# Scores from two rounded halves in four row bands, and the value product in pieces of 256 columns

## The chip, the cores and the metric

The kernel runs on all 8 cores of one Trainium2 chip, each core in its own copy of the program with its own data. The time is device microseconds of the slowest core. Three runs of the kernel before gave 685.66, 689.06 and 689.79 us, a median of 689.06 us.

## The reference

Two transformer layers over 2048 tokens of width 128, with 16 heads of 8 dimensions. The first layer is causal attention and a feed-forward block with ternary weights:

```
qkv = x @ Wqkv + bqkv
scores = einsum('bthd,bshd->bhts', q, k / sqrt(8)) + causal mask
context = einsum('bhts,bshd->bthd', softmax(scores), v)
out = context @ Wout + bout
h = bitlinear(x, w_fc) + gate * low rank ; y = bitlinear(relu(h)**2, w_proj)
```

The second layer has a linear attention, a second causal softmax attention with rotary embedding (16 heads of 8), and a mixture of 8 experts of which each token takes 2. Results stay in float32; a product of float32 operands on TensorE takes several passes over its columns.

## The kernel before, in words

Every core computes the whole first layer for all 2048 tokens (four chunks of 512). In the second layer a core holds 256 query tokens of its own (every eighth token) against all keys. Then come the experts for these 256 tokens.

**Operands of the scores.** Queries and keys are split into three bf16 parts. Six products of parts make one float32-like score, so one head needs 6 x 8 = 48 rows of the array (`SCORE_ROWS`), and two more rows carry the negative row maximum (`SHIFT_ROWS`). Two heads stand side by side, in rows 0 to 63 and 64 to 127. The parts are made by ScalarE (L195, L200) and VectorE (L271, L275), written to DRAM by SyncE's queue (L94) and read back in the order of rows (L102), for each chunk of queries and of keys. In the second layer the same is done at L1339, L1436, L1441, L94 and L102. The maxima of a job (four heads of one chunk of queries) are turned (L815), copied (L1021) and brought by two DMAs (L772) into the operand's last rows.

**A job.** First pass: L799 makes raw scores with queries on the partitions, L809 adds the mask, and VectorE takes row maxima of 1024 columns at a time (L996) from two slots of two PSUM banks. Second pass: L857 makes the transposed, shifted scores of one head (one key tile of 128 by up to 512 queries) in one of three banks, ScalarE takes the exponential (L928), GpSimd clears the corner of a diagonal tile (L960), and L879 multiplies the probabilities of four heads with the values: four float32 products of 9 output columns, side by side in the array's column groups, up to 512 columns wide. ScalarE moves the sums out (L949), L820 turns and L1025, L1027 normalise them; L825, L1032, L842 and L1049 make the output of a chunk. There are 16 jobs in the first layer and 4 in the second. In the second layer a bank of the second pass holds two heads of up to 256 columns, so one exponential does both.

**The order** of all this is made before the build by a planner (`Plan`), which steps a model clock (`Clock`) through the choices maximum, scores, product, network and special, and takes one by rules. TensorE, ScalarE and VectorE run their parts of that one list. The feed-forward block (L890 up, L896 down, 16 of each) is put between. Each layer has a front of its own before the list begins: projections, splits and staging.

## Time and profile before

| | us |
|---|---|
| median of 3 runs | 689.06 |
| the profiled execution, whole | 687.06 |
| its span, slowest core (core 6) | 685.2 |
| first maximum of layer 1 begins | 35.3 |
| first shifted score of layer 1 | 93.3 |
| last maximum of layer 1 done | 430.9 |
| second layer begins | 485.5 |
| first maximum, first shifted score there | 542.2, 569.2 |
| experts begin | 643.6 |

The stretches of the table are those of the view by stretch. In it the granted clock stands as a share of 2.4 GHz, as a mean over the stretch. Matmuls overlap and their ends are modelled, so a busy TensorE there may still be waiting.

### The profile page before, as it was taken

Reading aid. Unit: us, or ns where it says so; the run is one execution under the profiler, and the core shown is the slowest. Engines: PE = TensorE matmul, PEld = TensorE weight load, DVE = VectorE, ACT = ScalarE, POOL = GpSimd, SP = SyncE. Lnnn points to the kernel's source line nnn. Section 1 sums busy time; section 2 is a strip of 40 time slices with the busy share of each in tenths; the row PEclk is TensorE's granted clock in tenths of the full one; section 3 lists DMA queues with packets and bytes.
Section 4 is the critical chain, followed back from the end, with each engine's and each line's share of the span. In section 5 each row is a group of like instructions: output and inputs, shape, how many; then the busy total and the mean of one; then the engine's idle time right before and its main releaser. Section 6 shows DMA issues by size and latency. Waiting matters only on the chain. (4 is left out here: it accounts for less than half of the span.)

```text
span 685.2 us, 12665 instructions; the slowest of 8 cores (672.0 to 685.2 us)
## 1 busy us (share of the span) xinstructions
PE 596.9 (87%) x4978; PEld 260.6 (38%) x4978; DVE 506.6 (74%) x780; ACT 403.0 (59%) x911; POOL 122.3 (18%) x167
## 2 busy tenths in 40 slices
PE   4679889999999999999999999989775249999698
PEld 1424432323222333232333344424644004456497
DVE  5778799899999988988888888551485267991254
ACT  3512158788877877888887787554135004665342
POOL 3764220101010011010011112243553000000000
PEclk9968799999999999999999999956998556999699
DMA  5995700000000000000000000000559950000000
GB/s 134 263 238 119 148 1 1 2 1 1 1 2 1 1 1 2 1 2 2 2 1 1 2 3 2 2 1 0 174 115 226 273 128 2 2 4 2 1 1 9
DMA packets 35540, 32.11 MB, mean 47 GB/s; under 512 B 7156, under 2 KB 33924, under 8 KB 35220
## 3 DMA queue, kind: packets, MB, share of 16 engines
q1 hardware_dynamic: 31560, 26.05, 15.8%
q10 hardware_dynamic: 3920, 5.24, 2.6%
q8 instruction: 40, 0.66, 0.4%
q14 instruction: 20, 0.16, 0.1%
HBM read 21.17 MB, written 9.96 MB: 45 GB/s over the span
## 5 line engine op out<-in xcount | busy, mean ns | idle before, releaser
L996 DVE TENSOR_REDUCE a_part_max<-psum 128x2 f32<-128x1024 f32 (+3 forms) x336 | 379.2, 1170 | 60.7 <-PE psum L809 36.6
L928 ACT ACTIVATE a_probs<-psum 128x512 f32<-128x512 f32 (+8 forms) x768 | 335.1, 521 | 137.2 <-PE psum L857 73.9
L879 PE MATMUL psum<-a_probs,values 128*9 128x512 f32 (+15 forms) x1792 | 180.9, 479 | 2.1 <-POOL a_probs L960 1.7
L857 PE MATMUL psum<-qs,ks 50*128 50x512 bf16 (+3 forms) x640 | 166.6, 362 | 6.4 <-ACT a_probs L928 3.8
L799 PE MATMUL psum<-ks,qs 48*128 48x512 bf16 (+3 forms) x640 | 135.8, 359 | 10.6 <-DVE a_part_max L996 6.4
L857 PEld LDWEIGHTS psum<-qs,ks 50*128 50x128 bf16 x640 | 45.8, 94 | 159.3 <-ACT a_probs L928 139.3
L960 POOL TENSOR_SCALAR_AFFINE_SELECT a_probs<-a_probs 128x512 f32<-128x512 f32 x64 | 40.8, 638 | 330.1 <-ACT a_probs L928 329.7
L799 PEld LDWEIGHTS psum<-ks,qs 48*128 48x128 bf16 x640 | 35.6, 94 | 52.7 <-DVE a_part_max L996 32.4
L879 PEld LDWEIGHTS psum<-a_probs,values 128*9 128x9 f32 x1792 | 27.4, 89 | 56.6 <-issue 40.5
L799 PE MATMUL psum<-ks,qs_own 48*128 48x512 bf16 x96 | 24.2, 472 | 27.8 <-issue 15.6
L809 PE MATMUL psum<-future,rows 64*128 64x128 bf16 (+2 forms) x384 | 36.2, 218 | 0.0
L1025 DVE RECIPROCAL a_rden<-psum 128x16 f32<-128x16 f32 (+1 forms) x20 | 4.9, 247 | 37.2 <-PE psum L820 37.1
L809 PEld LDWEIGHTS psum<-future,rows 64*128 64x128 bf16 x384 | 25.6, 96 | 8.3 <-issue 0.5
L938 ACT ACTIVATE hidden<-psum 128x512 f32<-128x512 f32 x16 | 9.6, 597 | 29.6 <-PE psum L890 29.6
L857 PE MATMUL psum<-qs_own,ks 50*128 50x256 bf16 (+15 forms) x256 | 25.7, 235 | 0.0
L820 PEld LDWEIGHTS psum<-ident,a_ctx_rows 128*128 128x128 f32 x144 | 19.7, 210 | 12.4 <-DVE a_part_max L996 8.0
L820 PE MATMUL psum<-ident,a_ctx_rows 128*128 128x36 f32 x144 | 21.7, 298 | 1.4 <-ACT a_ctx_rows L949 1.1
L890 PE MATMUL psum<-cols,fcT 128*128 128x512 f32 x32 | 22.6, 796 | 0.0
L943 ACT COPY a_down_out<-psum 128x128 f32<-128x128 f32 x16 | 4.2, 265 | 30.1 <-PE psum L896 30.1
L896 PE MATMUL psum<-projT,hidden 128*128 128x128 f32 x128 | 21.0, 319 | 1.0 <-DVE x L1049 0.8
L1622 ACT ACTIVATE moe_silu<-psum 128x256 f32<-128x256 f32 x24 | 9.0, 383 | 20.1 <-PE psum L1603 14.3
L1627 POOL TENSOR_SCALAR n_var<-n_var 128x2 f32<-128x2 f32 x1 | 0.2, 219 | 115.0 <-DVE n_var L1672 115.0
(206 smaller groups left out, 561.9 us busy)
## 6 DMA issues: line engine op xcount, KB each, us to landing
ks<-parts SPq DMA_DIRECT2D x16, 384.0 KB, 8.1
parts<-a_probs SPq DMA_DIRECT2D x8, 384.0 KB, 3.1
qs<-parts SPq DMA_DIRECT2D x8, 384.0 KB, 6.1
parts<-a_probs SPq DMA_DIRECT2D x8, 256.0 KB, 3.6
gates<-in_tables SPq DMA_DIRECT2D x1, 2048.0 KB, 9.7
parts<-parts SPq DMA_DIRECT2D x4, 384.0 KB, 5.5
gates<-in_wg ACTq DMA_DIRECT2D x1, 1536.0 KB, 12.5
ups<-in_wu ACTq DMA_DIRECT2D x1, 1536.0 KB, 18.5
```

Of the source, the lines that this page charges most:

```text
L799: ins = pe.matmul(ps[:, bank + half, m * w:(m + 1) * w], qs[rows(half, False), cq, 2 * j + pr, i * P:(i + 1) * P], ks[rows(half, False), 2 ...
L809: ins = pe.matmul(ps[:, bank + half, 0:len(prs) * w].rearrange("p (m w) -> p m w", w=w)[:, :, masked + after:], c["rows64"][these, part], ...
L820: ins = pe.matmul(ps[:, bank, i * HR:(i + 1) * HR], ctx_rows[:, n % 2, i * P:(i + 1) * P], heads_of_rows, start=True, stop=True)
L857: ins = pe.matmul(bank[:, m, skip:W], ks[rows(half, True), 2 * j + pr, t * P:(t + 1) * P], qs[rows(half, True), cq, 2 * j + pr, skip:W], s ...
L879: ins = pe.matmul(ps[32 * g:32 * g + D + 1, O0, skip:W], values[:, t, HQ * j + g, :], probs[:, k % RING, g % 2, g // 2, skip:W], start=(t ...
L890: ins = pe.matmul(ps[:, bank_of(b), :], fcT[:, what * P:(what + 1) * P], cols[:, n * CH:(n + 1) * CH], start=True, stop=True)
L896: ins = pe.matmul(ps[:, bank_of(b), 0:P], relu[:, g, what * P:(what + 1) * P], projT[:, g, :], start=(g == 0), stop=(g == G - 1))
L928: act.activation(probs[:, k % RING, half, prs[0]:prs[-1] + 1, skip:W], ps[:, bank_of(b), :].rearrange("p (h q) -> p h q", h=HB)[:, :, skip:W],
L938: act.activation(relu[:, g, :], ps[:, bank_of(e), :], ACT.Relu).then_inc(exped, 1)
L960: pool.affine_select(out=corner, in_=corner, compare_op=ALU.is_ge, fill=0.0, base=0, pattern=[[0, 2], [0, 2], [1, masked]], channel_multip ...
L996: dve.tensor_reduce(part_max[live, b, :, kc].rearrange("p (h m i) -> p h m i", h=2, m=2)[:, :, prs[0]:prs[-1] + 1, i], ps[live, bank:bank ...
L1622: act.activation(silu[:, u % G, :], ps[:, u % G, 0:OWN], ACT.Silu).then_inc(silued, 1)
```

## The change

Queries and keys are rounded to float32r (a float32 with a shorter mantissa) as a high and a low half. Three products of halves make a score, so a head needs 3 x 8 = 24 rows, plus the two rows of the maximum, and four heads stand side by side in bands of 32 rows (`BAND`). The halves are spread to their rows by TensorE itself, with a 0/1 table (`place`, L88 and L89), and moved out by ScalarE. The trips through DRAM are gone in both layers. The negative maxima come into the operand in the same way: an identity product of the operand plus four products of the maxima (L919, L921), copied back by ScalarE (L969), in place of L815, L1021 and the two DMAs.

The value product of a group of more than 511 columns is two products of 256. Row maxima are now taken two heads at a time, also on the diagonal. In the second layer a bank holds one head, so there are 256 exponentials where there were 128. The value bias moved out of the values into the output bias. In the first layer the columns, projections, placings and values are entries of the planner's list, whose rules were replaced by a search that keeps the best partial orders.

```diff
-SCORE_ROWS = PRODUCTS * D
-SHIFT_ROWS = 2
+GROUPS, BAND = 4, P // 4
+PRODUCT_ROWS, SHIFT_ROWS = 3 * D, 2
+def placed(pe, target, place, high, low, y, band):
+    rows = slice(BAND * band, BAND * (band + 1))
+    pe.matmul(target, place[rows, 2 * y, :], high[rows], start=True, stop=False)
+    return pe.matmul(target, place[rows, 2 * y + 1, :], low[rows], start=False, stop=True)
...
-def stage_parts(sp, rows_of, parts_dram, chunk, staged):
-    by_half = parts_dram.rearrange("(a b d) r t -> b (d r) a t", b=2, d=D)
-    for half in range(2):
-        sp.dma_start(rows_of(half, slice(64 * half, 64 * half + SCORE_ROWS), chunk), by_half[half]).then_inc(staged, 16)
...
+    def project_high(act, bank, u):
+        act.activation(high[:, u % HELD, :], ps[:, bank, :], ACT.Identity, bias=bias_of(u)).then_inc(high_made, 1)
+    def project_low(dve, bank, u):
+        dve.wait_ge(high_made, u + 1)
+        return dve.scalar_tensor_tensor(out=low[:, u % HELD, :], in0=ps[:, bank, :], scalar=bias_of(u), in1=high[:, u % HELD, :],
+                                        op0=ALU.add, op1=ALU.subtract)
...
-                        for half in range(2):
-                            ins = pe.matmul(ps[:, bank + half, m * w:(m + 1) * w],
-                                            qs[rows(half, False), cq, 2 * j + pr, i * P:(i + 1) * P],
-                                            ks[rows(half, False), 2 * j + pr, kc * CH:kc * CH + w],
+                        for half in range(2):
+                            band = rows(2 * pr + half, PRODUCT_ROWS)
+                            ins = pe.matmul(ps[:, bank + half, begin:begin + w], qs[band, cq, j, i * P:(i + 1) * P],
+                                            ks[band, j, kc * CH:kc * CH + w],
...
-                    ins = pe.matmul(bank[:, m, skip:W], ks[rows(half, True), 2 * j + pr, t * P:(t + 1) * P],
-                                    qs[rows(half, True), cq, 2 * j + pr, skip:W],
+                band = rows(s, PRODUCT_ROWS + SHIFT_ROWS)
+                ins = pe.matmul(ps[:, bank_of(b), skip:W], ks[band, j, t * P:(t + 1) * P], qs[band, cq, j, skip:W],
...
-                    ins = pe.matmul(ps[32 * g:32 * g + D + 1, O0, skip:W], values[:, t, HQ * j + g, :],
-                                    probs[:, k % RING, g % 2, g // 2, skip:W], start=(t == 0), stop=(k == plan.last[n]),
+                    ins = pe.matmul(ps[32 * g:32 * g + D + 1, O0, low:high], values[:, t, HQ * j + g, :],
+                                    probs[:, k % RING, g, low:high], start=(t == low == 0), stop=(k == plan.last[n]),
...
+                if kind == "turn":
+                    pe.matmul(ps[:, bank_of(b), 0:W], identr[:], qs[:, cq, j, :], start=True, stop=False, skip_group_check=True)
+                    for i in range(TQ):
+                        ins = pe.matmul(ps[:, bank_of(b), i * P:(i + 1) * P], max_parts[:, n % 2, i, :], identr[:],
+                                        start=False, stop=True, skip_group_check=True)
...
-                    for half in range(2):
-                        row = 64 * half + SCORE_ROWS
-                        sp.dma_start(qs[row:row + SHIFT_ROWS, cq, 2 * j:2 * j + 2, :].rearrange("o b q -> o (b q)"),
-                                     max_rows[half * R:(half + 1) * R, n % 2, :]).then_inc(max_loaded[n % 2], 16)
...
-        def part(u, y):
-            source, ready, done = ((flat, added, part0), (rest, rested, part1))[y]
+        def place_move(u):
+            for band in range(GROUPS):
+                act.wait_ge(place_made, GROUPS * u + band + 1)
```

Three places of the list are those on which the prediction rests. First, SyncE's queue in the first layer before the maxima, where keys and queries came back in rows. Before:

```order
L162 DMA ks<-in_ones 2x16384 x2
L94 DMA parts<-a_probs 128x3x512
L94 DMA parts<-a_probs 128x2x512
L94 DMA parts<-a_probs 128x512
L94 DMA parts<-a_probs 128x3x512
L94 DMA parts<-a_probs 128x2x512
L94 DMA parts<-a_probs 128x512
L102 DMA qs<-parts 48x8x512 x2
```

And of the change, on TensorE's queue at its start (`p_high`, `p_low` are the halves; the target is a bank of the ring):

```order
L247 MATMUL psum<-ident,xn 128x128 x4
L295 MATMUL psum<-cols,wqkv 128x512
L295 MATMUL psum<-cols,p_wk 128x512
L88 MATMUL psum<-p_high,place 128x512
L89 MATMUL psum<-p_low,place 128x512
L88 MATMUL psum<-p_high,place 128x512
L89 MATMUL psum<-p_low,place 128x512
L247 MATMUL psum<-ident,xn 128x128 x4
L810 MATMUL psum<-ks,qs 128x256 x2
```

The writes and reads of DRAM are gone; the maxima (L810) follow on the placings of the first band (of 32 placings of two products each in this layer). The queue before the first shifted score keeps 72 products of maxima (before 76), and 6 up and 4 down units of the feed-forward block (before 12 and 9).

Second, TensorE's queue in the middle of the first jobs. Before, at the entry to a cycle of three scores, four maxima, one score and a value product, which then repeats:

```order
L857 MATMUL psum<-qs,ks 128x512 x2
L799 MATMUL psum<-ks,qs 128x512 x2
L857 MATMUL psum<-qs,ks 128x512
L879 MATMUL psum<-a_probs,values 9x512 x4
L857 MATMUL psum<-qs,ks 128x512 x3
L799 MATMUL psum<-ks,qs 128x512 x4
```

And of the change:

```order
L893 MATMUL psum<-a_probs,values 9x256 x4
L870 MATMUL psum<-qs,ks 128x512
L810 MATMUL psum<-ks,qs 128x512 x2
L870 MATMUL psum<-qs,ks 128x512
L893 MATMUL psum<-a_probs,values 9x256 x4
L870 MATMUL psum<-qs,ks 128x512 x2
L810 MATMUL psum<-ks,qs 128x512 x2
L903 MATMUL psum<-cols,fcT 128x512
L810 MATMUL psum<-ks,qs 128x512 x2
L870 MATMUL psum<-qs,ks 128x512 x2
L893 MATMUL psum<-a_probs,values 9x256 x4
```

Half a value product (four heads, 256 columns) now stands between each maximum with two scores, and units of the feed-forward block (L903, L909) stand in this stretch: 10 up and 8 down between the first shifted score and the last maximum, where there were 3 down. Over the layer the queue enters a run of value products 207 times, before 157.

Third, the end of the first layer on TensorE's queue. Before:

```order
L890 MATMUL psum<-cols,fcT 128x512
L820 MATMUL psum<-ident,a_ctx_rows 128x36 x4
L890 MATMUL psum<-cols,fcT 128x512
L825 MATMUL psum<-ident,a_ctx_tok 128x128 x4
L890 MATMUL psum<-cols,fcT 128x512
L842 MATMUL psum<-wo,a_ctx_cols 128x128 x4
L896 MATMUL psum<-projT,hidden 128x128 x16
```

And of the change:

```order
L893 MATMUL psum<-a_probs,values 9x256 x4
L893 MATMUL psum<-a_probs,values 9x128 x4
L831 MATMUL psum<-ident,a_ctx_rows 128x36 x4
L836 MATMUL psum<-ident,a_ctx_tok 128x128 x4
L854 MATMUL psum<-wo,a_ctx_cols 128x128 x4
```

The last chunk's four up and four down units no longer stand behind the last job; the ups are before the last maximum and the downs between the scores of the last jobs.

## Rows read from the trace of the kernel before

**Rows 1.** The page of the kernel before: the span, and busy time of each engine.

```profile
span 685.2 us, 12665 instructions; the slowest of 8 cores (672.0 to 685.2 us)
...
PE 596.9 (87%) x4978; PEld 260.6 (38%) x4978; DVE 506.6 (74%) x780; ACT 403.0 (59%) x911; POOL 122.3 (18%) x167
```

**Rows 2.** Busy time by stretch (us from the span's start; the second row names the columns).

```profile
core 6: us, PE busy (x) PEld busy (x) DVE busy (x) ACT busy (x) POOL busy (x), PEclk, DMA share, GB/s
0.00:35.30 35.30, 18.82 (x68) 10.50 (x70) 22.07 (x70) 16.19 (x27) 20.80 (x32) 0.95 0.78 202
35.30:93.30 58.00, 48.01 (x223) 22.99 (x223) 46.53 (x50) 9.55 (x21) 27.00 (x27) 0.76 0.66 143
93.30:430.90 337.60, 329.83 (x2771) 108.60 (x2774) 302.73 (x338) 274.26 (x594) 32.24 (x52) 0.99 0.01 2
430.90:485.50 54.60, 49.12 (x317) 20.67 (x309) 18.24 (x84) 27.36 (x74) 19.66 (x30) 0.72 0.01 1
485.50:542.20 56.70, 31.47 (x158) 24.22 (x159) 32.23 (x88) 17.60 (x34) 20.98 (x25) 0.83 0.77 202
542.20:569.20 27.00, 14.36 (x57) 2.56 (x58) 18.18 (x20) 0.00 (x0) 0.00 (x0) 0.50 0.59 156
569.20:643.60 74.40, 70.55 (x1197) 39.78 (x1194) 46.89 (x67) 44.38 (x132) 0.00 (x0) 0.91 0.01 2
643.60:685.20 41.60, 34.71 (x198) 31.27 (x198) 19.77 (x66) 13.62 (x30) 1.63 (x3) 0.90 0.02 4
```

**Rows 3.** The same by stretch, for VectorE's row-maximum reductions (L996) alone.

```profile
35.30:93.30 58.00, 37.27 (x34) 0.76 0.66 143
93.30:430.90 337.60, 285.06 (x256) 0.99 0.01 2
```

**Rows 4.** Timeline at 145 to 150 us (start us, us, engine, line, operation).

```profile
145.30 4.73 DVE L996 TENSOR_REDUCE a_part_max<-psum 128x2 f32<-128x1024 f32 x4
...
147.03 0.39 PE L857 MATMUL psum<-qs,ks 50*128 50x512 bf16 x1
147.03 0.60 PE L799 MATMUL psum<-ks,qs 48*128 48x512 bf16 x2
...
147.45 2.06 ACT L928 ACTIVATE a_probs<-psum 128x512 f32<-128x512 f32 x4 [0.30 <-PE psum L857]
...
148.10 0.39 PE L857 MATMUL psum<-qs,ks 50*128 50x512 bf16 x1
...
148.42 1.05 PE L879 MATMUL psum<-a_probs,values 128*9 128x512 f32 x8
...
149.40 0.39 PE L857 MATMUL psum<-qs,ks 50*128 50x512 bf16 x1
```

**Rows 5.** Who waited for whom, 93.3 to 430.9 us (total us, times, longest).

```profile
PEld psum L857 <- ACT a_probs L928: 125.0, 231, 1.0
```

**Rows 6.** Timeline of the first chunk's way to the projections, 9 to 13 us.

```profile
9.52 0.58 ACT L204 COPY cols<-psum 128x512 f32<-128x512 f32 x1 [6.33 <-PE psum L354]
...
10.25 2.05 PE L362 MATMUL psum<-cols,wqkv 128*128 128x512 f32 x2 [0.77 <-ACT cols L204]
...
12.40 0.69 ACT L195 ACTIVATE p_flat<-psum,bias 128x512 f32<-128x512 f32 x1 [2.19 <-PE psum L362]
```

**Rows 7.** ScalarE's exponentials by shape (busy us, mean ns).

```profile
L928 ACT ACTIVATE a_probs<-psum 128x512 f32<-128x512 f32 x456 | 237.3, 609 | 89.5 <-PE psum L857 47.5 <-PE psum L863 41.6
...
L928 ACT ACTIVATE a_probs<-psum 128x256 f32<-128x256 f32 x72 | 24.0, 397 | 9.7 <-PE psum L857 9.1 <-PE psum L863 0.6
```

**Rows 8.** Timeline at the end of the first layer, TensorE.

```profile
470.68 2.07 PE L890 MATMUL psum<-cols,fcT 128*128 128x512 f32 x2
...
480.46 1.80 PE L896 MATMUL psum<-projT,hidden 128*128 128x128 f32 x14 [0.75 <-DVE x L1049]
```

**Rows 9.** Timeline at the start of the second attention, 528 to 544 us.

```profile
528.87 0.11 DVE L1055 MEMSET a_part_max<- 64x64 f32 x1
...
543.33 2.37 DVE L996 TENSOR_REDUCE a_part_max<-psum 64x2 f32<-64x1024 f32 x2 [14.35 <-PE psum L809]
```

More of the change, by code:

```diff
@@ new lines, in operands, with product_at @@
+    def operands(self, state, n, unit):
+        cq, j = self.jobs[n]
+        return max(state.placed.get((0, cq, j), self.arrives.get(("q", cq), NEVER)),
+                   state.placed.get((1, unit[2], j), self.arrives.get(("k", unit[2]), NEVER)))
+    def product_at(self, state):
+        k, low, high = self.pieces[state.weighed]
+        n, (t, skip, masked) = self.groups[k]
+        at = dict(state.exped)[k]
+        if masked and self.W == CH and low == skip:
+            at = max(state.pool, at) + Clock.CLEAR
+        return max(at, state.moved[1]) if self.start[n] == k else at
```

1304 lines of the change are left out of this document (671 added, 633 removed).

## The prediction

> **What bounds the kernel now.** I began with the page [rows 1]: TensorE is busy 87% of the span, VectorE 74%, ScalarE 59%. A mean over stages says little, so I read busy time by stretch [rows 2]. The longest stretch, first shifted score to last maximum of layer 1, is 337.6 us: VectorE works 302.7 of them, 285.1 in row maxima alone [rows 3], ScalarE 274.3, TensorE "busy" 329.8. Which of them sets the pace is read from the timeline [rows 4]: a cycle runs from the score at 147.03 to that at 149.40, 2.37 us, and two reductions of 4.73 / 4 = 1.18 us make 2.37. So VectorE sets the steady pace and TensorE's busy time holds waits inside. The waits [rows 5] say that scores wait 125.0 us for exponentials that free their bank, 231 times: the ring of three banks is full. VectorE is idle 35 us of the stretch.
>
> Outside it time goes to waits for data. Until 35.3 us no maximum runs, and the DMA engines are busy 0.78; between 35.3 and 93.3 VectorE works 46.5 of 58.0. From 485.5 to 569.2 DMA is again busy (0.77, 0.59), ScalarE almost idle [rows 2]. The end of layer 1, 430.9 to 485.5, is feed-forward work at a mean clock of 0.72.
>
> The profiled execution took 687.06 us, 1.9 more than its span; the median of the runs is 2.0 above it.
>
> **1. Start to first shifted score (now 93.3 [rows 2]).** Removed: writing parts to DRAM and reading them back. The way to the first maximum becomes columns 0.58, projection 2.05 for two, high half 0.69 [rows 6], low half (taken as 0.69 too), a placing of two products at one pass, and its move 0.69. From 9.52 that gives 9.52 + 0.58 + 2.05 + 0.69 + 0.69 + about 1 + 0.69 = 15.2; the projection is divided over banks of a ring and the normalisation of the chunk shares ScalarE and VectorE, for which I add 4: first maximum at 19, not 35.3. But this start isn't a chain, it is VectorE's work: 72 products of maxima stand before the first score where 76 did, so reductions 37.3 [rows 3] x 72 / 76 = 35.3, six low halves 4.1, and what the stretch held beside reductions (46.5 - 37.3 = 9.2, of which about 8 stays): 47.5. At today's share of busy time, 46.5 / 58.0 = 0.80, it takes 59.4. First score at 19 + 59 = 78: **-15**. Bounds: VectorE never idle, -26; at 0.7 (ScalarE now makes each placing's move, and VectorE waits for it) -5. SyncE's queue loses those transfers and nothing stands behind them.
>
> **2. First score to last maximum (337.6).** VectorE's reductions stay 285. ScalarE gets 16 turn copies of 0.58 = 9 and perhaps 6 of moved feed-forward work: 274 + 15 = 289, still under 338. TensorE:
> - Value products of full width are two runs of 256 columns. Columns streamed are unchanged, but the array goes from row-tiled scores to value products and back 50 times more. The price of going over: value product at 148.42 to next score 149.40 is 0.98, its columns at four passes are 4 x 0.21 = 0.84 (0.21 = 0.60 - 0.39, two maxima against one score [rows 4]), so 0.13 after it; the score at 148.10 to the product at 148.42 is 0.32 against 0.21, 0.10 before it. 50 x 0.23 = +11.5.
> - 15 feed-forward units moved in, 0.86 each (2.07 for two less the latency [rows 8]) = +13; turns +5.
> - Masks in more and narrower pieces, on about 90 diagonal units: +5 to +10.
> - Four bands where two halves were: eight streams of 512 columns per group of four heads (four scores, four maxima) take 4 x 0.21 = 0.86 now, half of that if four always ran together. But scores go out one or two at a time, as banks come free [rows 5], and four maxima are taken two by two. I take a third of the possible: 136 full groups x 0.43 = 59, a third is **-20**.
> Sum on TensorE: 11.5 + 13 + 5 + 8 - 20 = +17. VectorE and the ring hide part (35 us of its idle time are there), the rest of its waits shift with it: **+10**, bounds -25 (bands fully used, then VectorE's 302.7 is the floor) and +30.
> On the first of these: that leaving a product costs 0.13 and entering it 0.10 is the trace's. The Trainium skill says the same in kind (TensorEngine Tiling (Array Packing), Key Properties: changing the tiling mode drains TensorE) and it speaks against this change, which changes mode more often; the trace agrees with 0.23 us per product run. Without that rule the term would be zero and the sum 11.5 lower.
>
> The price of a rounded (float32r) matmul is in no row. Nearest on one side is bf16, 0.21 us per 512 columns [rows 4]; on the other float32, 0.84 by the same working. I take one pass, 0.21: both halves are rounded by ScalarE and VectorE when they are written, and no partial products of a wide mantissa remain, which makes it nearer to the bf16 row. Two passes is a rival.
>
> **3. End of layer 1 (54.6).** The last chunk's four up and four down units stood here: 2.07 for two at 470.68, and 1.80 for the fourteen records at 480.46 [rows 8], with squares and waits between them from 470.68 to 485.5, 14.8 us in all. The normalisation, flip and projection stay, with the first unit of a chunk waiting for them, and I let 7 us of the 14.8 stay as waits for them: **-8** (-12 to 0).
>
> **4. Start of layer 2 to its first score (now 485.5 to 569.2).** At 528.87 VectorE clears its maxima and then waits 14.35 us until 543.33 [rows 9], for rows that go through DRAM. The first score is at 569.2, 40.3 after 528.9, as the negative maxima take the same way. Now: twelve maxima units of 2.37 / 2 = 1.18 [rows 9] = 14.2, a turn and its copy about 3, and placings' moves, which partly take the time before: twenty on ScalarE, 16 of 0.58 and 4 of 0.4 = 11, less the parts' casts that go, +5. 22 after 528.9, at 551: **-18** (-22; -6 if the half-clock of 0.50 here stretches the products as well).
>
> **5. Attention of layer 2 (74.4).** A bank holds one head: 256 exponentials of up to 256 columns where 128 of two heads were. Slope (609 - 397) / 256 = 0.83 ns per column [rows 7], so 609 - 425 = 184 ns are fixed; back to back they are 2.06 / 4 = 515 apart [rows 4], so 94 of it overlaps and 90 are paid: 128 x 0.09 = 11.5, on a ScalarE with 44.4 of 74.4 busy. TensorE holds three heads ahead and not six: **+4** (-8 to +12).
>
> **6. Experts (41.6):** untouched, 0.
>
> Sum: -15 + 10 - 8 - 18 + 4 = -27. Profiled 660, and 662 for the median.
>
> **Rivals.** One per cent of 689 is 7 us, about what a measurement can tell from no change.
> - *A: the bands really run side by side.* Then the long stretch is VectorE's: 302.7 / 0.97 = 312, and some feed-forward work, 315 in place of my 348: 662 - 33 is 629, range 612 to 640. For it: scores and maxima now differ in bands, and two maxima plus two scores can be at once in the array. Against: the full ring [rows 5]. Chance 0.15. The Trainium skill (TensorE: Matmul & The Clock Gate, Packing small matmuls) gives 3.07 times for four row tiles of 512 columns; by that the saving would be 136 x 0.86 x (1 - 1 / 3.07) = 79, an estimate from its figure, in place of my 20, and no row here shows four bands.
> - *B: the start is not shorter.* ScalarE's placing moves (32 of 0.58 = 19 us, where DMA did the work) come between exponentials and the start stays near 90, and the long stretch grows to 355: terms 1 and 2 become -3 and +17, the sum -8 and the time 681 (675 to 697). For it: VectorE's low halves wait for ScalarE's high halves, in one line. Against: ScalarE works only 9.6 us between 35.3 and 93.3 [rows 2], so it has room. Chance 0.13.
> - *C, slower: a rounded matmul takes two passes.* 0.43 per 512 columns; eight streams per group then cost 0.86 more on 160 groups less what the bands hide. Counted at 0.6 per full group, 136 x 0.6 = 82 on a TensorE with no slack: 662 + 73 is 735 (710 to 760). It passes the time of before when a group costs 27 / 136 = 0.2 us more, from about 1.5 passes. Against: nothing but the working above. Chance 0.09.
> - *D, slower: the clock.* The granted clock is 0.99 in the long stretch but 0.50 from 542.2 to 569.2 and 0.72 at the layer's end [rows 2], where TensorE works less. With narrower bands and waits between, part of the long stretch could fall to half speed. If 80 us of it ran at 1.2 GHz with TensorE the bound, 80 x 0.6 = 48: 710 (695 to 740). Over the time of before it takes some 45 us at half clock. Chance 0.11.
> - That the change does not do what it says I hold for excluded in the orders of instructions; only its prices are open.
>
> The forecast keeps 0.52, with 640 to 680 as its own range. Range of all: A's lower end and most of D's: 625 to 712. Faster by over 1% (under 682): 0.52 + A's 0.15 + 0.05 of B = 0.72. Within 1%: 0.06 of B and 0.03 of the low ends of C and D, 0.09. Slower: 0.17 of C and D and 0.02 of B, 0.19.
>
> **What would show it.** First shifted score at 78, not before 67 or after 88. A maximum with its score starting less than 0.21 us apart in four bands would carry A; the same records 0.43 apart carry C. Value runs of 256 columns with gaps of 0.1 each side carry the +11.5. Long stretch 348, with a clock of 0.95 or more; under 0.9 is D. Last maximum to layer 2: 47. First maximum of layer 2 at most 5 us after VectorE is ready, first score 22 after. ScalarE has 896 exponentials, mean of those with 256 columns near 400. I am wrong above all if the bands save more than a third, if the first stretch fills VectorE better than 80%, or if the price of float32r is not one pass.

## The result, and the profile after

The changed kernel took 810.55 us (median of four runs, 809.23 to 813.52), the kernel before 688.96 in the same comparison: a ratio of 1.179, 95% interval 1.173 to 1.185. Forecast were 662 us, range 625 to 712. It is slower by 18%. In some executions the cores of one die show a lower granted clock than the others and the time is some per cent longer; the ratios are of executions without this, the medians of all.

The page of the profiled execution (813.52 us whole), span and busy time by engine:

```profile
span 811.8 us, 15872 instructions; the slowest of 8 cores (785.0 to 811.8 us)
...
PE 748.7 (92%) x6500; PEld 417.2 (51%) x6500; DVE 494.9 (61%) x771; ACT 456.3 (56%) x1101; POOL 121.6 (15%) x169
```

Against [rows 1] VectorE does about the same work (495 us, before 507), ScalarE some more (456, before 403), and TensorE is busy 749 us, before 597. Busy time by stretch, cut at the same events as [rows 2], columns as there (granted clock third from the end):

```profile
0.00:21.80 21.80, 8.26 (x16) 3.61 (x16) 10.94 (x51) 5.64 (x9) 7.80 (x18) 1.00 0.48 131
21.80:98.30 76.50, 71.49 (x310) 41.75 (x311) 45.55 (x52) 31.29 (x56) 30.55 (x30) 1.00 0.00 1
98.30:503.00 404.70, 401.17 (x4151) 191.75 (x4151) 307.44 (x354) 295.80 (x627) 45.09 (x67) 0.86 0.01 2
503.00:552.10 49.10, 45.25 (x316) 25.92 (x308) 17.97 (x83) 24.48 (x67) 15.14 (x26) 0.72 0.00 1
552.10:618.90 66.80, 49.58 (x198) 33.97 (x198) 26.23 (x78) 25.22 (x46) 18.83 (x24) 0.72 0.22 58
618.90:638.50 19.60, 13.67 (x65) 5.24 (x65) 17.72 (x22) 2.04 (x5) 2.53 (x2) 0.61 0.73 220
638.50:771.00 132.50, 123.06 (x1259) 82.64 (x1259) 50.26 (x72) 59.67 (x265) 1.08 (x3) 0.53 0.02 5
771.00:811.80 40.80, 36.25 (x198) 32.32 (x198) 18.77 (x60) 12.15 (x28) 0.55 (x1) 0.88 0.01 4
```

| stretch | before | after | change | forecast |
|---|---|---|---|---|
| start to first shifted score | 93.3 | 98.3 | +5.0 | -15 |
| to last maximum of layer 1 | 337.6 | 404.7 | +67.1 | +10 |
| end of layer 1 | 54.6 | 49.1 | -5.5 | -8 |
| layer 2 to its first score | 83.7 | 86.4 | +2.7 | -18 |
| attention of layer 2 and its output | 74.4 | 132.5 | +58.1 | +4 |
| experts | 41.6 | 40.8 | -0.8 | 0 |

Two stretches hold nearly the whole loss. In both the granted clock is lower: 0.86 in the long stretch where it was 0.99 [rows 2], 0.53 in the attention of layer 2 where it was 0.91. One level of the clock is 1.2 GHz (0.50), the other 2.4: of 404.7 us, (1 - 0.86) / 0.5 = 28% were at 1.2 GHz, of the attention of layer 2 94%.

What a group costs at 1.2 GHz is read from the timeline of TensorE's matmuls (start us, us, line):

```profile
127.38 0.79 PE L870 MATMUL psum<-qs,ks 26*128 26x512 f32 x1
127.39 0.80 PE L810 MATMUL psum<-ks,qs 24*128 24x512 f32 x2
127.39 0.79 PE L870 MATMUL psum<-qs,ks 26*128 26x512 f32 x1
128.11 1.04 PE L893 MATMUL psum<-a_probs,values 128*9 128x256 f32 x8
129.08 0.79 PE L870 MATMUL psum<-qs,ks 26*128 26x512 f32 x1
```

Two scores and two maxima run side by side in the four bands, all in 0.80 us, and half a value product follows. 127.38 to 129.08 is 1.70 us for half a group, 3.40 for a whole one, and VectorE needs 2.37 [rows 4]. So TensorE sets the pace here, with no gap in its record, and the clock stays low until 135 us. At 2.4 GHz:

```profile
152.45 0.51 PE L870 MATMUL psum<-qs,ks 26*128 26x512 f32 x2
152.45 0.50 PE L810 MATMUL psum<-ks,qs 24*128 24x512 f32 x2
...
153.68 0.49 PE L870 MATMUL psum<-qs,ks 26*128 26x512 f32 x1 [0.24 <-ACT a_probs L957]
```

Four matmuls are done in 0.51 us, and a lone one takes 0.49, where a lone one of bf16 took 0.39 [rows 4]. The bands do run side by side. The Trainium skill (TensorE: Matmul & The Clock Gate, Packing small matmuls) gives 3.07 times for four row tiles. The trace agrees in kind: four take 0.51 us together, where four lone durations are 4 x 0.49 = 1.96, 3.8 times as much. In a stream that is not packed they would overlap in part (0.49 + 3 x 0.21 = 1.12, an estimate with the 0.21 of [rows 4]), and the gain is 2.2 times. This was rival A's mechanism, and it did not bring the stretch below the 337.6 us of before.

By the column of the granted clock this core is at 1.2 GHz from 98 to 135 us, 251 to 271, 357 to 380, 391 to 404 and 456 to 476, 113 us in all. The first of its rises, in three stretches one after the other, and the unit of the feed-forward block that stands in the middle one:

```profile
129.20:132.60 3.40, 3.40 (x28) 0.84 (x28) 2.42 (x3) 2.17 (x5) 0.00 (x0) 0.50 0.00 0
132.60:136.00 3.40, 3.40 (x24) 2.37 (x28) 1.76 (x3) 1.71 (x5) 0.34 (x1) 0.63 0.02 5
136.00:139.40 3.40, 3.40 (x48) 1.22 (x40) 3.21 (x3) 2.89 (x6) 0.11 (x1) 1.00 0.00 0
```

```profile
112.44 2.07 PE L903 MATMUL psum<-cols,fcT 128*128 128x512 f32 x2
...
133.21 2.06 PE L909 MATMUL psum<-projT,hidden 128*128 128x128 f32 x8
```

Such a unit takes 128 rows. It stood before the rises at 135 and 404 us, but none stood right before the other three, and the units at 112.44 (first line) and 120.28 were followed by no rise. So one such unit is not what raises the clock.

One warning on that column: on this core the page shows 1.00 for the first 95 us, but a float32 product of 512 columns takes 2.04 us there, and such products take 1.12 where the clock is 1.00 (L903 of the bf16 variant below, 149.45 us). Until the first change on record the column reads 1.00. Core 0, whose record begins earlier, has 0.72 for the first 100 us:

```profile
41.58 2.04 PE L295 MATMUL psum<-cols,p_wk 128*128 128x512 f32 x2
```

```profile
0.00:100.00 100.00, 81.56 (x374) 47.03 (x375) 60.30 (x108) 40.62 (x73) 38.35 (x48) 0.72 0.11 29
```

### The profile page after: what moved, and what is told of

It reads as the page before. It is cut to its first block and busy times, and to the rows that moved or that the text cites. A ratio compares the mean times of both kernels' runs of the same rounds, so it can differ in the third digit from the quotient of the medians.

```text
span 811.8 us, 15872 instructions; the slowest of 8 cores (785.0 to 811.8 us)
## 1 busy us (share of the span) xinstructions
PE 748.7 (92%) x6500; PEld 417.2 (51%) x6500; DVE 494.9 (61%) x771; ACT 456.3 (56%) x1101; POOL 121.6 (15%) x169
## 5 line engine op out<-in xcount | busy, mean ns | idle before, releaser
L1041 DVE TENSOR_REDUCE a_part_max<-psum 128x2 f32<-128x1024 f32 (+2 forms) x368 | 384.7, 1082 | 138.1 <-PE psum L822 73.0
L957 ACT ACTIVATE a_probs<-psum 128x512 f32<-128x512 f32 (+17 forms) x896 | 352.8, 464 | 158.3 <-PE psum L870 91.2
L893 PE MATMUL psum<-a_probs,values 128*9 128x256 f32 (+6 forms) x2688 | 220.8, 430 | 0.7 <-ACT a_probs L957 0.3
L870 PE MATMUL psum<-qs,ks 26*128 26x512 f32 (+3 forms) x640 | 205.2, 512 | 2.5 <-ACT a_probs L957 1.3
L810 PE MATMUL psum<-ks,qs 24*128 24x512 f32 (+3 forms) x640 | 160.0, 501 | 0.3 <-DVE a_part_max L1041 0.3
L870 PEld LDWEIGHTS psum<-qs,ks 26*128 26x128 f32 x640 | 91.1, 204 | 113.4 <-ACT a_probs L957 82.3
L810 PEld LDWEIGHTS psum<-ks,qs 24*128 24x128 f32 x640 | 68.4, 209 | 32.4 <-issue 16.6
L870 PE MATMUL psum<-qs_own,ks 26*128 26x256 f32 (+15 forms) x256 | 57.6, 461 | 2.6 <-ACT a_probs L957 1.9
L870 PEld LDWEIGHTS psum<-qs_own,ks 26*128 26x128 f32 x256 | 39.7, 283 | 26.1 <-ACT a_probs L957 21.3
L810 PE MATMUL psum<-ks,qs_own 24*128 24x512 f32 x96 | 39.3, 764 | 5.5 <-DVE a_part_max L1041 5.1
L822 PE MATMUL psum<-future,rows 32*128 32x64 bf16 (+5 forms) x768 | 42.9, 235 | 0.0
L810 PEld LDWEIGHTS psum<-ks,qs_own 24*128 24x128 f32 x96 | 17.3, 296 | 14.7 <-DVE a_part_max L1041 12.0
L874 PEld LDWEIGHTS psum<-rows,late_keys 16*128 16x128 bf16 x256 | 21.8, 131 | 2.5 <-issue 1.2
```

The source lines that it names most:

```text
L810: ins = pe.matmul(ps[:, bank + half, begin:begin + w], qs[band, cq, j, i * P:(i + 1) * P], ks[band, j, kc * CH:kc * CH + w], start=(begin ...
L822: ins = pe.matmul(target, c["rows32"][band, part], late, start=False, stop=(part, hidden) == masked[-1], skip_group_check=True)
L870: ins = pe.matmul(ps[:, bank_of(b), skip:W], ks[band, j, t * P:(t + 1) * P], qs[band, cq, j, skip:W], start=True, stop=not (masked and lat ...
L874: ins = pe.matmul(ps[:, bank_of(b), skip:skip + masked], late_keys(band), c["rows32"][band, 0, 0:masked], start=False, stop=True, skip_gro ...
L893: ins = pe.matmul(ps[32 * g:32 * g + D + 1, O0, low:high], values[:, t, HQ * j + g, :], probs[:, k % RING, g, low:high], start=(t == low = ...
L957: act.activation(probs[:, k % RING, s, skip:W], ps[:, bank_of(b), skip:W], ACT.Exp).then_inc(exped, 1)
```

## The experiments

The edits are to the changed kernel unless said. Stretches are from the slowest core unless said; "attention 2" is from the first to the last shifted score of layer 2: 68.0 us at clock 0.94 before, 123.4 at 0.53 in the change. Rows shown are the long stretch and, where there is a second, attention 2 (columns as in [rows 2]). Attention 2 before and in the change:

```profile
569.20:637.20 68.00, 66.93 (x1153) 37.10 (x1151) 45.61 (x63) 43.68 (x129) 0.00 (x0) 0.94 0.01 2
```

```profile
638.50:761.90 123.40, 119.48 (x1239) 80.05 (x1239) 47.89 (x61) 57.50 (x261) 0.00 (x0) 0.53 0.02 5
```

All runs in one table, times and stretches in us. Some of them compute something else and are there for their times alone: with two bands or one, some heads are computed from the operands of another; with 64 rows a score is the sum of two heads'; "before, 16 rows" leaves out two thirds of the products of a score. Where no ratio or range is given the kernel ran once or twice, so only differences of several per cent, or such as all eight cores show, are read.

| | time | long stretch, clock | attention 2, clock |
|---|---|---|---|
| before | 689 | 338, 0.99 | 68, 0.94 |
| change | 811 | 405, 0.86 | 123, 0.53 |
| whole products | 842 | 421, 0.81 | 122, 0.54 |
| scores twice | 954 | 498, 0.77 | 139, 0.54 |
| bf16 | 729 | 353, 0.93 | 105, 0.53 |
| before, halves | 688 | 339, 0.99 | 70, 0.90 |
| two bands | 1005 | 578, 0.60 | 142, 0.52 |
| one band | 1402 | 889, 0.50 | 203, 0.52 |
| 64 rows, masks 32 | 908 | 404, 0.97 | 221, 0.52 |
| same, bf16 | 802 | 364, 0.99 | 170, 0.52 |
| before, 16 rows | 891 | 513, 0.53 | 97, 0.54 |
| wide products | 824 | 408, 0.86 | 125, 0.53 |
| filler in layer 2 | 895, 925 | 398, 0.88 | 207, 0.52 |
| all 64, bf16 | 715 | 350, 1.00 | 88, 0.89 (core 1) |
| all 64, float32r | 770 | 383, 1.00 | 111, 0.76 |
| late network | 820 | 415, 0.86 (clock of core 0) | 122, 0.54 |
| 32 rows | 782 | 371, 0.97 | 122, 0.54 |

### First round: passages, more work, type, width

```diff
-hooks={...}, begin=9000, piece=2 * P)
+hooks={...}, begin=9000)
```

> The changed kernel with the value product of layer 1 in one run of 512 columns again (the order is made anew for it); layer 2 is as in the change. Theory, share of streaming: the granted clock falls because four bands side by side shorten the streams while the passages between scores and value products stay as long, and there are twice as many of them per group. One run of 512 halves the passages, so the clock of the long stretch comes back from 0.86 to 0.95 or more and the stretch from 405 to about 350 us; layer 2 stays at 0.53 and 132 us. Whole time 745 to 765 us. Rival 1, the operands: float32r or 24 and 26 rows of the array hold the clock down whatever the pieces: the stretch stays at 0.86 and 400 us, whole time 805 to 815. Rival 2, the order: more passages cost in time and not in clock: 10 to 20 us less at the same clock.

Measured 841.55 us (ratio to before 1.215, 1.208 to 1.222), slower than the change.

```profile
98.20:518.70 420.50, 415.47 (x3283) 182.58 (x3283) 307.80 (x357) 295.27 (x631) 44.20 (x67) 0.81 0.00 1
```

Neither side had this. The clock fell further (0.81 to 0.82 between 100 and 500 us on all eight cores, in the change 0.84 to 0.92 between 100 and 460) with fewer passages between scores and products, though the order was made anew as well. My theory that the passages keep the clock down fell.

```diff
-ins = pe.matmul(ps[:, bank_of(b), skip:W], ks[band, ...], qs[band, ...], ...)
+for again in range(2):
+    ins = pe.matmul(ps[:, bank_of(b), skip:W], ks[band, ...], qs[band, ...], ...)
```

> The changed kernel with each shifted score computed twice into the same bank, in both layers: 896 more matmuls, same order, same result. Theory, share of streaming: the second stream fills time in which the array had nothing and the clock rises: long stretch at 0.95 or more and 340 to 370 us, attention of layer 2 above 0.8 of full clock and 132 down to 90 to 105 us. Whole time 700 to 740 us, shorter with more work. Rivals (operands of few rows hold the clock down; or TensorE is simply full): the clock stays at 0.86 and 0.53 and the time grows by about 160 x 0.43 x 2 halves at low and half of that at high clock, 50 to 90 us, to 860 or more.

Measured 953.77 us, runs 920 to 986, as the rivals had it: more matmuls of 26 rows bring no clock. The rows are of the slowest core; the other seven have 0.80 to 0.84 between 100 and 590 us.

```profile
94.70:592.40 497.70, 493.23 (x4730) 247.17 (x4725) 312.68 (x354) 302.95 (x627) 45.30 (x67) 0.77 0.01 1
...
747.40:886.40 139.00, 135.54 (x1495) 99.61 (x1496) 48.13 (x61) 59.09 (x261) 0.00 (x0) 0.54 0.01 2
```

```diff
-F32R = mybir.dt.float32r
+F32R = mybir.dt.bfloat16
```

> The changed kernel with every float32r tile (halves, queries, keys, maxima, tables) in bf16, so scores have about 16 bits of mantissa and not 24; instructions and order are the same. Theory, share of streaming: bands are the same, a stream is as long, only what stands before and after it may shrink (0.49 us for a lone score of 512 columns in float32r, 0.39 in bf16 before): clock as low as in the change, 0.75 to 0.85, time 780 to 815 us. Rival, float32r costs clock or passes: the clock returns to 0.9 and over, and the time to 700 or under.

Measured 729.37 us, 81 less than the change, and neither side was right: much shorter than the theory said, but attention 2 stayed at 0.53. With 26 rows the type alone moves the clock of the long stretch, 0.86 to 0.93.

```profile
94.50:447.90 353.40, 343.08 (x4143) 139.94 (x4147) 303.79 (x354) 288.26 (x627) 45.04 (x67) 0.93 0.01 2
...
571.10:675.70 104.60, 99.77 (x1240) 49.99 (x1241) 47.93 (x62) 57.01 (x261) 0.00 (x0) 0.53 0.04 11
```

The weight loads of the maxima, in the change and in bf16 (least, median, longest ns):

```profile
L810 PEld LDWEIGHTS psum<-ks,qs x640: 181/182/333, 21.8 to 500.3; 24*128 24x128 f32 x160
```

```profile
L810 PEld LDWEIGHTS psum<-ks,qs x640: 90/91/147, 20.7 to 445.4; 24*128 24x128 bf16 x160
```

A load of 128 columns takes 182 ns in float32r and 91 in bf16. The Trainium skill (TensorE: Matmul & The Clock Gate, LDWEIGHTS) works the duration out from the columns, columns / 1.2 ns; for 128 that is 107 ns, an estimate from its figure. Here two types differ by a factor of two at equal columns, and the measurement decides.

```diff
-for g in range(HQ):                    # kernel before
-    ins = pe.matmul(..., probs[..., skip:W], ...)
+for low, high in ([(skip, W)] if W - skip < CH else [(0, CH // 2), (CH // 2, CH)]):
+    for g in range(HQ):
+        ins = pe.matmul(..., probs[..., low:high], ...)
```

> The kernel before with each value product of 512 columns in two of 256 directly one after the other: the width alone, with no further passages between scores and products. Theory: width costs only four more weight loads and starts per group, 136 groups by under 0.05 us on a TensorE that waits anyway: same time within 1%, 686 to 696 us, clock unchanged at 0.90. Rival, the width of 256 itself costs (weights loaded anew are not hidden): 136 x 0.2 = 27 us more, about 715.

Measured 687.86 us, ratio 0.998 (0.995 to 1.001), as expected: in the kernel before, the width of 256 is free.

```profile
96.00:435.10 339.10, 331.18 (x3641) 132.73 (x3641) 303.05 (x340) 274.32 (x594) 32.78 (x53) 0.99 0.01 2
```

### Second round: side by side, rows, type

```diff
-return slice(BAND * group, BAND * group + count)
+return slice(64 * (group % 2), 64 * (group % 2) + count)      # two bands
+return slice(0, count)                                         # one band
+begin = 64 * (group % 2)                                       # 64 rows
+return slice(begin, begin + (64 if count in (PRODUCT_ROWS, PRODUCT_ROWS + SHIFT_ROWS) else count))
```

> The changed kernel with scores, maxima and masks of heads 0 and 2 from the first band and those of 1 and 3 from the third (rows 0 and 64), so at most two matmuls run side by side; two heads of four are computed from the operands of another. Instructions, their number and order are unchanged. Whole products (slower, clock 0.76) and doubled scores (slower, clock still 0.77) have felled the theory that more passages alone set the clock; three are left. A, side by side: four bands at once leave the array without a stream in the rest of the time; with two, streams last longer, clock of the long stretch 0.95 or more, time 700 to 760. B, few rows: only 26 of 128 rows work in a matmul, and with two at once fewer than before; clock as low or lower than 0.86 and time 850 or over. C, float32r: its weights take 0.18 us to load where bf16 took 0.09, and the array stands meanwhile: clock about as now, time 810 to 860.

> The same with all four heads from the first band, nothing side by side; three heads of four are computed from another's operands. A: streams of scores and maxima last 8 x 0.21 = 1.7 us per group at full clock, clock 0.95 and over, and TensorE sets the pace with about 1.7 + 0.85 + passages and weights: long stretch 136 x 3.3 + 50 = 500 us, whole about 880, at a high clock. B: clock falls below the change's in layer 1, whole over 1000. C: weights can't be loaded beside a stream of their own band: clock low, whole over 1000.

> Two positions as in the two-band kernel, but each matmul takes 64 rows (two bands' operands at once, so scores are sums of two heads): the shape of the kernel before in float32r. Against the two-band kernel only the number of rows differs. A and C: as the two-band kernel within 2%. B: the clock is higher by 0.1 or more than there, and the time shorter.

> The kernel with 64 rows and two positions, in bf16: the matmuls of the kernel before in the order, the pieces and the front of the change. Against the 64-row float32r kernel only the type differs. C: clock 0.9 and over, long stretch 340 to 350 us, whole 650 to 690. A: the same as its float32r twin, less 0.1 us per lone matmul. If neither this one nor its twin has a high clock, it is the order and the pieces that set it.

Measured 1004.97, 1401.66, 907.73 and 802.40 us. The long stretch with two bands, with one, and with 64 rows:

```profile
97.40:675.30 577.90, 577.26 (x4150) 269.32 (x4148) 314.86 (x355) 305.92 (x629) 45.10 (x67) 0.60 0.00 1
```

```profile
102.60:991.50 888.90, 888.90 (x4147) 482.21 (x4148) 317.55 (x356) 319.28 (x628) 45.09 (x67) 0.50 0.00 1
```

```profile
99.50:503.60 404.10, 403.46 (x4151) 200.27 (x4147) 311.24 (x355) 302.35 (x628) 45.23 (x67) 0.97 0.01 2
```

Theory A of this round (side by side keeps the clock down) fell: the less runs side by side, the lower the clock. Between two bands and 64 rows only the rows of scores and maxima differ, and the clock goes from 0.60 to 0.97. That is theory B. One rival stays in this pair: a matmul of 26 rows fits one band of 32, one of 64 takes two, so the size of the block changes with the number of rows; the run with 32 rows below tells them apart. The bf16 twin of the 64 rows, at 0.99, took 363.5 us against 404.1, so the type costs time at a full clock too, though 363.5 and the whole of 802 are above what I expected. The one-band kernel also settles rival C of the prediction, two passes: two scores in one band, at 1.2 GHz,

```profile
602.68 1.22 PE L870 MATMUL psum<-qs,ks 26*128 26x512 f32 x2
```

take 0.43 us more than the one of 0.79, and 512 columns at 1.2 GHz are 0.427: float32r makes one pass. In layer 2 the two kernels with 64 rows were much worse than expected, 221 and 170 us, and at 0.52 although their scores take 64 rows. There masks of 16 and 32 rows stood between scores of 64; the later pair has masks of 64 rows as well.

### Third round: the kernel before on few rows, and layer 2

```diff
-return slice(64 * half, 64 * half + SCORE_ROWS + (SHIFT_ROWS if shifted else 0))   # kernel before
+return slice(64 * half + 32, 64 * half + SCORE_ROWS + (SHIFT_ROWS if shifted else 0))
```

> The kernel before with each score and each maximum over 18 and 16 rows of the array (rows 32 to 49 of a half) where it had 50 and 48; masks take 32 rows. It leaves out two thirds of the products of a score. Number, order, columns, type and positions of all matmuls stay. Theory, rows at work: the granted clock follows how much of the array's rows work over time. Two positions of 26 rows gave 0.60 in the long stretch, two of 64 rows 0.97, in the same order and type. So the clock falls here too: from 0.99 to 0.6 to 0.85 in the long stretch, attention of layer 2 from 0.94 to near 0.5, and the time rises to 800 us or more though no stream is longer. Rival, the type or the order of the change: here both are those before, so clock and time stay, 686 within 2%.

Measured 891.13 us, with the order, columns, type and count of the kernel before:

```profile
92.50:605.20 512.70, 511.34 (x2775) 145.70 (x2774) 307.06 (x339) 280.18 (x594) 32.54 (x52) 0.53 0.00 1
...
743.30:840.30 97.00, 96.36 (x1153) 44.91 (x1151) 46.88 (x63) 44.46 (x129) 0.00 (x0) 0.54 0.01 2
```

The clock of both attentions fell to 0.53 and 0.54, on this core; over the whole run all eight cores lie between 0.61 and 0.63, where the kernel before has 0.90 to 0.92. Nothing of the change is in it but fewer rows, in scores, maxima and masks (masks 32 where they had 64), and with them blocks of 32 rows for 64.

```diff
-ins = pe.matmul(ps[32 * g:32 * g + D + 1, O0, low:high], values[:, t, HQ * j + g, :],
+ins = pe.matmul(ps[32 * g:32 * g + wide, O0, low:high], values[:, t].rearrange("p h d -> p (h d)")[:, begin:begin + wide],
```

> The changed kernel with value products of up to 32 output columns where 9 were (the columns of the heads behind come too, and are not read); same result. Theory, rows at work, in the form that columns count as well: products then use 128 of 128 columns of the array and not 36, the clock of the long stretch rises from 0.86 to 0.95 or more and the time falls to 720 to 770. In the form that rows alone count: clock unchanged, and weight loads of 32 columns cost 0 to 10 us, 810 to 820.

Measured 824.23 us (ratio 1.195, 1.186 to 1.204), no clock gained and some 14 us more than the change. The output columns of the value product do not raise the clock.

```profile
98.40:506.70 408.30, 404.48 (x4140) 202.10 (x4141) 307.46 (x354) 295.81 (x627) 45.12 (x67) 0.86 0.01 2
```

```diff
+if late_keys and s % 2 == 0:
+    pe.matmul(ps[:, bank_of(b), 0:W], identr[:], qs[:, cq, j, :], start=True, stop=True)
```

> The changed kernel with one more matmul ahead of every second score of layer 2: 128 rows, 128 columns out, 256 in, float32r, into the bank that the score then overwrites, 128 in all. Theory, rows at work: full rows raise the clock of the attention of layer 2 from 0.53 to 0.8 or more, and it gets shorter, 123 down to 85 to 110 us, with more work. If the clock stays, the 128 cost 0.3 to 0.45 us each and the stretch grows to 160 to 180.

Measured 895.14 and 925.01 us. The clock stayed at 0.52 and each of 128 fillers cost (207 - 123) / 128 = 0.65 us, with the passages that it adds. A miss: full rows now and then, among scores of 26 rows, were not enough.

```profile
636.90:844.20 207.30, 207.16 (x1368) 127.57 (x1367) 48.51 (x61) 64.97 (x261) 0.00 (x0) 0.52 0.00 1
```

```diff
-F32R = mybir.dt.float32r
+F32R = mybir.dt.bfloat16
...
-return slice(BAND * group, BAND * group + count)
+return slice(64 * (group % 2), 64 * (group % 2) + 64)
```

> The 64-row kernel in bf16 once more, with the masks too over 64 rows (before, 16 and 32 rows stood between scores of 64 rows, and each passage in the second attention cost 0.12 us and more). Scores are sums of two heads' as there. Now the matmuls of both attentions have the shapes of the kernel before, in the order and with the one-head banks of the change. Rows at work: clock of the second attention near 0.94 as before and 70 to 85 us. Rival, one head per bank and the new order: clock at 0.53 and 110 us or more as in the change.

Measured 714.81 us.

```profile
94.40:444.30 349.90, 344.02 (x4135) 142.31 (x4148) 305.17 (x354) 292.38 (x629) 45.23 (x67) 1.00 0.01 2
```

This is core 4, the slowest. On it and on core 5 the upper level of the clock in attention 2 reads 0.81, and attention 2 takes 92.8 us at a mean of 0.73 on core 4; on the other six cores the upper level is 1.00, and it takes 86 to 88 us. Core 1:

```profile
565.90:654.30 88.40, 82.61 (x1240) 49.53 (x1241) 46.89 (x62) 57.26 (x261) 0.00 (x0) 0.89 0.04 10
```

The long stretch is at 1.00 and 349.9 us. Attention 2 gets most of its clock back, 0.89 where the kernel before has 0.94, and part of its time, 88.4 us where I expected 70 to 85. (The expectation of the last run below takes the 92.8 and 0.73 of core 4.) So one head per bank and the new order don't keep the clock at 0.53.

### Fourth round: what was open

```diff
-"fc": 45000, "pr": 52000}
+"fc": 90000, "pr": 92000}
```

> The changed kernel with the feed-forward units barred from the start of layer 1 (their tables may be turned only after 90 us in the order's reckoning, before 45 and 52): 6 up and 4 down units leave the queue ahead of the first shifted score. Theory: this start is bound by TensorE at half clock (71.5 us busy in 76.5, a unit takes 2.06 us), so the first score comes 10 x 2.06 = about 18 to 21 us earlier, near 78, and the same work turns up later, cheaper where the clock is high. Rival: VectorE and its waits (45.6 us of work in the 76.5) bound the start, as I forecast; then the first score moves by under 5 us, 93 or later.

```profile
21.40:92.70 71.30, 63.52 (x254) 36.18 (x255) 42.29 (x49) 26.78 (x46) 22.49 (x20) 1.00 0.00 1
92.70:507.40 414.70, 410.88 (x4192) 191.34 (x4188) 311.28 (x361) 299.08 (x636) 48.91 (x72) 0.92 0.01 2
```

The 0.92 is not to be trusted: this core (3) has its first change on record at 284 us and reads 1.00 until then, while a score at 120.01 takes 0.79 us, the duration at 1.2 GHz. Core 0, on record from 20 us on, has 0.86 in the same time, as in the change:

```profile
92.70:507.40 414.70, 410.27 (x4250) 193.43 (x4246) 311.78 (x365) 303.75 (x647) 50.13 (x74) 0.86 0.01 2
```

The first score came at 92.7, 5.6 us earlier where one side said 20 and the other under 5; the whole took 819.88 us. TensorE's 10 units were not all of the bound: it is now busy 63.5 of 71.3. So this start has no single owner.

```diff
-band = rows(s, PRODUCT_ROWS + SHIFT_ROWS)
+band = rows(s, BAND)                       # and rows(2 * pr + half, BAND) in the maxima
```

> The changed kernel with scores and maxima over all 32 rows of a band, of which the last six to eight hold zeros: same result. If the clock follows the number of rows that an instruction takes, zeros or not, a quarter more of them raises it in the long stretch from 0.86 to 0.88 to 0.95, time 760 to 800 us. If it follows blocks of 32 rows, or rows with something in them, nothing moves: 805 to 820 us and the clock as in the change.

Measured 781.57 us, the same result as the change in 29 us less.

```profile
95.50:466.60 371.10, 366.22 (x4145) 181.62 (x4147) 306.87 (x354) 294.26 (x627) 45.04 (x67) 0.97 0.01 2
...
608.20:730.60 122.40, 118.48 (x1240) 79.80 (x1240) 47.91 (x61) 57.57 (x261) 0.00 (x0) 0.54 0.03 7
```

Six to eight more rows that add nothing (zeros in the queries) raise the clock of the long stretch from 0.86 to 0.97. It is one run, but on all eight cores the clock is 0.95 to 0.97 between 100 and 460 us, and 0.84 to 0.92 in the change. Both kernels use bands of 32 rows, so here the number of rows counts and not the size of the block, even with zeros in them, at least in float32r. Scores, maxima and masks (26, 24 and 32 rows) also become equal in rows by it; the kernel before mixes 50, 48 and 64 at 0.99, which speaks against that as the cause. It did nothing in layer 2 (0.54). There the 256 masks keep their 16 rows; whether that is why was not tested.

```diff
-return slice(BAND * group, BAND * group + count)
+return slice(64 * (group % 2), 64 * (group % 2) + 64)      # type as in the change
```

> The 64-row kernel with masks over 64 rows too, in float32r: it differs from its bf16 twin (long stretch 349.9 us at 1.00, second attention 92.8 at 0.73) by the type alone, and completes a table of two by two with the change (404.5, 123.4) and the change in bf16 (353.4, 104.6). If float32r costs its longer weight load (0.18 against 0.09 us) whatever the clock: long stretch 385 to 405 us at 0.95 and over. If it costs only by keeping the clock down where rows are few: 350 to 360. Second attention 100 to 130 us by the first, 93 to 100 by the second.

Measured 770.25 us.

```profile
100.40:482.90 382.50, 381.53 (x4148) 196.51 (x4148) 311.52 (x355) 299.23 (x629) 45.24 (x67) 1.00 0.01 2
...
609.60:720.10 110.50, 108.50 (x1239) 78.58 (x1239) 47.28 (x61) 58.51 (x261) 0.00 (x0) 0.76 0.01 4
```

The type alone costs 382.5 - 349.9 = 32.6 us in the long stretch, both at 1.00, and 110.5 - 88.4 = 22.1 in attention 2. With 26 rows in four bands it costs 404.7 - 353.4 = 51.3, and there the clock differs too. From the 64-row kernel of the second round this one differs by the rows of its masks alone: attention 2 goes from 220.6 us at 0.52 to 110.5 at 0.76. So in layer 2 the rows of the masks count as well; whether by their number or by the passages between blocks of unequal size, no run tells. The 32-row kernel is quicker in the long stretch than this one, 371.1 against 382.5 us, at almost the same clock: there the four bands do bring time. No version of the changed kernel beats the kernel before.

## Why the prediction was wrong

**Two steps failed in the long stretch: the price of the type and the clock, which had no term.** Term 2 said +10 and it was +67.1. Its parts as the runs separate them, in this order:

| step | long stretch | us |
|---|---|---|
| new order, pieces, masks (all 64, bf16) | 337.6 to 349.9 | +12.3 |
| bf16 to float32r (all 64, float32r) | to 382.5 | +32.6 |
| 64 rows in halves to 32 in four bands (32 rows) | to 371.1 | -11.4 |
| 32 rows to 24 and 26 (the change) | to 404.7 | +33.6 |

In another order the parts differ: with few rows the type costs 51.3, and in bf16 the step from 64 rows to 26 in bands costs 353.4 - 349.9 = 3.5.

The +12.3 is near the +10, but that is luck: my +10 held -20 for the bands, which this kernel does not have. The bands brought 11.4 where I had 20. The +11.5 for passages can't be read apart from the rest of the +12.3; that width is free is shown, what a passage costs at full clock was not tested alone.

The price of a rounded matmul was wrong: one pass was right, but I took the pass for the price. The weight load is 0.09 us longer and a lone matmul 0.10, in hundreds of phases of scores and maxima; that the load is what makes the 32.6 us is likely, but no run tests it apart.

**Rival D named the clock, with a chance of 0.11.** It let 80 us of the long stretch fall to 1.2 GHz for +48; 113 did (28% of 404.7), and the last step of the table, in which the clock goes from 0.97 to 0.86, is +33.6. It had nothing for layer 2, where 94% of 132.5 us were at 1.2 GHz. Of its two reasons "narrower bands" held in the long stretch; waits between did not, as TensorE has none in its record at 1.2 GHz (3.40 of 3.40 us busy). The Trainium skill (TensorE: Matmul & The Clock Gate, What's actually happening) has the gate follow how busy TensorE has been. Here two kernels with a TensorE busy all through, two bands and 64 rows, ran at 0.60 and 0.97, so busy time in the profile did not foretell the clock. The rows that the instructions took did, in the long stretch; in layer 2 those of the scores did not do it alone.

**Term 5, +4, was +58.** I counted ScalarE's 128 exponentials, which did cost little (59.7 us busy in 132.5). By the same steps, for attention 2: 68.0 to 88.4, +20.4, with 64 rows in every score and mask (one head per bank, other masks and order, clock 0.89); the type +22.1, with the clock down to 0.76; few rows +12.9, clock 0.53. All three were missing from the term. What of the first step is the bank and what the order stays open, and so does why the type lowers the clock.

**Term 1, -15, was +5.** The first maximum came at 21.8 (19 forecast) and VectorE had 45.6 us of work (47.5). The step that failed is today's share of 0.80: it was 45.6 / 76.5 = 0.60. TensorE was busy 71.5 of 76.5 at half clock, a projection at 2.04 us where I allowed for it in the first only. The late network moved the first score by 5.6 us of the 20 that a TensorE bound would give, so that alone isn't the cause; projections, placings, moves and VectorE's low halves wait on each other in turn, as the waits of the stretch show (us in all, times, longest). How the rest divides is not settled. One reading of the rows was wrong here too: a float32 product leaves two records (16 up units are 32 records of L890), so the 2.05 us "for two" of [rows 6] and the 2.07 of [rows 8] are one product each, at 1.2 GHz; at 2.4 GHz one takes 1.12. The 0.86 for a unit in term 2 is a price for the high clock alone.

```profile
ACT p_high L301 <- PE psum L295: 10.5, 6, 2.6
DVE p_low L305 <- ACT p_high L301: 8.7, 4, 3.3
```

**Term 4, -18, was +2.7.** Once VectorE was ready it went as forecast: 17.6 us, from 620.9 to the first score, where I had 17 for the maxima and the turn. But VectorE was ready 68.8 us into layer 2 and not 43.4 + 5:

```profile
572.12 0.79 PE L88 MATMUL psum<-high,place 32*128 32x512 f32 x2 [4.88 <-DVE low L1498]
...
603.32 0.80 PE L88 MATMUL psum<-high,place 32*128 32x512 f32 x2 [1.71 <-DVE low L1498]
...
620.89 0.11 DVE L1101 MEMSET a_part_max<- 64x64 f32 x1
```

```profile
PE psum L88 <- DVE low L1498: 8.2, 4, 4.9
```

Five placings, from 572.12 to the one at 603.32, stand on TensorE's queue in turn with the projections. Four of them wait for a low half, 8.2 us in all (last line), and within each the four moves on ScalarE take 0.63 us each (0.4 for the queries) with two banks between them, on which TensorE waits again. Before, a DMA brought these rows. The +5 counted ScalarE's work and not this chain; how the 20 us divide is not settled.

**Term 3, -8, was -5.5,** and the experts stayed. Rival A's side by side came true without its time, as VectorE's 302.7 us were not the bound (307.4 busy in 404.7). Of rival B the longer start came true (98.3, it had 90). C was refuted as it stood (two passes), though float32r did cost.

## What to carry to other kernels

Packing small matmuls into row bands makes each one take fewer rows. On this kernel, in the long stretch, the granted clock fell with them and not with idle time. So price a change of shape at both clocks, and where a band has unused rows, try letting the instruction take them as zeros (29 us here, in one run, for no work; nothing in layer 2). A type that needs one pass can still cost, here as much as the clock did: read weight load and lone matmul, not only the pass. Before you trust a clock column, hold it against the duration of one known matmul. When data movement by DMA is replaced by TensorE and ScalarE, count the chain on their queues and not the sum of their work.

## What was not expected of the hardware

- The kernel before, with scores and maxima of 18 and 16 rows in place of 50 and 48 and masks of 32 in place of 64, went in the long stretch from 0.99 to 0.53 of full clock, and as a whole from 689 to 891 us.
- Rows of zeros count in the long stretch: 26 to 32 rows, 0.86 to 0.97. Output columns of the value product, 9 to 32, did not (0.86).
- Weight loads of 128 columns: 182 ns in float32r, 91 in bf16.
- In layer 2, with scores of 64 rows, masks of 16 and 32 rows in place of 64 took the clock from 0.76 to 0.52 and attention 2 from 110.5 to 220.6 us.
- TensorE can stay at 1.2 GHz for over 100 us with no gap on record (one band: 888.9 us busy of 888.9, at 0.50).
